# A rebuilt front of a patch-embedding, attention and routing kernel: paired images, folded projections, and a new order on every engine

**Trace summary.** How to read it: one execution, slowest core, us unless ns; L and a number is a source line. 1 busy time by engine, 2 the same in 40 slices (tenths; PEclk the granted TensorE clock), 3 DMA queues, 4 the chain that set the end, 5 groups by cost and what they waited for, 6 DMA issues and landing times.

```text
span 335.8 us, 7272 instructions
## 1 busy us (share of the span) xinstructions
PE 262.9 (78%) x2094; PEld 211.1 (63%) x2095; DVE 168.6 (50%) x637; ACT 135.8 (40%) x222; POOL 158.9 (47%) x187
## 2 busy tenths in 40 slices
PE   0298898997895997597897799879999999998000
PEld 0033347755574776487454698779999999997000
DVE  0404406065858596369846543335555555554056
ACT  1002427516540952442140154435555555552032
POOL 8100040040007777760774778735666666665330
PEclk9997999999999799699597899999999999999655
DMA  6999666076094944110100523633443343332533
GB/s 188 312 311 354 240 181 273 17 208 205 0 335 124 400 105 95 40 43 3 45 18 19 154 63 71 77 44 49 50 51 52 43 57 50 50 50 24 129 137 125
DMA packets 37318, 40.24 MB, mean 120 GB/s; under 512 B 11220, under 2 KB 31218, under 8 KB 36912
## 3 DMA queue, kind: packets, MB, share of 16 engines
q1 hardware_dynamic: 26528, 33.43, 32.6%
q0 software_dynamic: 8896, 5.63, 11.8%
q10 hardware_dynamic: 1872, 0.91, 1.1%
HBM read 27.99 MB, written 12.40 MB: 120 GB/s over the span
## 4 chain that ended last, share of the span: by engine, by line
PE 55%; DMA 14%; DVE 9%; SPq 9%; ACT 7%; issue 3%; POOL 1%; ACTq 1%; DVEq 0%; POOLq 0%
PE bank L1309 21%; PE bank L1316 9%; DMA wall<-in_xrim 6%; PE bank L1089 6%; PE bank L1110 5%; PE bank L1169 4%; DMA vblkT<-vT 3%; SPq L341 3%; SPq L348 3%; DMA wall<-sums_odd 2%; ACT vblk L594 2%; PE bank L1176 2%; PE bank L1096 1%; ACT kblk L656 1%; PE bank L1299 1%
## 5 line engine op out<-in xcount | busy, mean ns | idle before, releaser
L468 POOL DMA_INDIRECT lists<-rows,idx x64 | 63.0, 984 | 61.6 <-DVE idx L906 42.7
L1309 PE MATMUL bank<-kblk 128*128 128x128 f32 x640 | 79.6, 278 | 4.0 <-ACT kblk L656 2.6
L1309 PEld LDWEIGHTS bank<-kblk 128*128 128x128 f32 x640 | 75.5, 194 | 5.7 <-issue 4.8
L651 ACT ACTIVATE vblkT<-bank 128x512 f32<-128x512 f32 x40 | 23.9, 598 | 59.2 <-PE bank L1309 59.2
L1089 PE MATMUL bank<-wall,wconv 128*128 128x512 f32 (+1 forms) x64 | 33.5, 673 | 16.6 <-DMA wall<-in_xmain 15.1
L656 ACT ACTIVATE kblk<-wall 128x1024 f32 x40 | 42.2, 1056 | 7.8 <-issue 4.8
L1316 PE MATMUL bank<-wall,vblkT 128*128 x320 | 43.4, 279 | 0.7 <-DVE vblkT L980 0.7
L1316 PEld LDWEIGHTS bank<-wall,vblkT 128*128 128x128 f32 x320 | 39.5, 194 | 1.4 <-issue 1.1
L503 POOL DMA_INDIRECT sums_even<-kblk,ids x20 | 31.3, 1564 | 10.4 <-issue 4.5
L503 POOL DMA_INDIRECT sums_odd<-kblk,ids x20 | 31.2, 1562 | 9.7 <-issue 8.4
L1089 PEld LDWEIGHTS bank<-wall,wconv 128*128 128x128 f32 (+1 forms) x64 | 13.1, 214 | 32.2 <-issue 31.3
(11 more groups left out here) (196 smaller groups left out, 340.7 us busy)
## 6 DMA issues: line engine op xcount, KB each, us to landing
wall<-in_wexp SPq DMA_DIRECT2D x16, 768.0 KB, 7.7
wall<-in_xmain SPq DMA_DIRECT2D x3, 1536.0 KB, 9.0
kblk<-lists SPq DMA_DIRECT2D x40, 64.0 KB
wall<-in_taps SPq DMA_DIRECT2D x2, 960.0 KB, 8.6
wall<-in_xmain SPq DMA_DIRECT2D x2, 768.0 KB, 13.0
wall<-in_xrim SPq DMA_DIRECT2D x4, 384.0 KB, 13.5
sums_odd<-filler SPq DMA_DIRECT2D x1, 1088.0 KB, 6.4
kblk<-kT SPq DMA_DIRECT2D x32, 32.0 KB
```

What stands on the lines that cost most here:

```text
L468: pool.indirect_dma_start(out=lists, out_offset=bass.IndirectOffsetOnAxis(ap=idx[:, q, n:n + 1].bitcast(U32), axis=0), in_=rows[:, q * TPQ ...
L651: ac.activation(act[:, s, :], bank[2 * s][:, :], ACT.Silu).then_inc(act_ok, 1)
L1309: last = T.matmul(bank[2 * s + c8 // HC][:, c8 % HC * P:(c8 % HC + 1) * P], wcur[:, s, c8 * P:(c8 + 1) * P], xT[:, s, :], start=True, stop ...
```

**Timings so far.**

- median of 3 runs: 335.99 us (333.51 to 336.15)
- profiled execution, its own time / its span: 337.6 us / 335.8 us
- mean granted TensorE clock: 0.927
- busy: TensorE, VectorE, ScalarE, GpSimd: 78%, 50%, 40%, 47%
- first expert matmul starts / last ends: 185.7 us / 304.5 us

**Task.**

```
y   = conv16x16([x, x shifted right, left, down, up]) + conv_b       # 768*5 -> 128 for each patch
h   = (layernorm(y, eps 1e-3) * gamma + beta) @ dense_w + dense_b
q, k, v = split(h @ w_qkv.T), 8 heads of 16; attention among the 16 tokens of an image
h   = layernorm(h + softmax(q k^T / 4) v @ w_o.T)
# routing: softmax over 4 groups and over 4 experts in each group; the best two of each,
# the second only where the two sum to at most 0.9; weights renormalized; 16 experts
out = layernorm(h + sum_e weight_e * (silu(h @ W1[e]) * (h @ W3[e])) @ W2[e])
```

**Patch.** Convolution puts tokens on partitions directly (the data are the stationary side), its bias comes in as an added row, and the turn after it goes. The dense layer with gamma and beta is multiplied into the query, key and value weights once; the residual is made from the same normalized tile with folded weights, and its bias by one more matmul. Two neighbouring images share 32 rows of a scores tile: queries (and probabilities) of each stand in a padded pair, zeros in the other's half, and two matmuls accumulate, so that scores and context fill one bank and not two. Probabilities are not normalized; the context is. Keys and values are written interleaved into one buffer and spread by one DMA for each head, in quarters 0 and 1 half from SyncE's and half from GpSimd's queue. Softmax, norms and router have fewer VectorE steps. The four seeding adds come before the first scatter and not behind it. The fixed order of all engines and the assignment of PSUM banks are new, and 24 small matmuls run ahead of the first convolution.

```diff
-        TOKM, ATT = bank[1], bank[1]
-        VT, CTX = bank[2:4], bank[2:4]
-        SC, KB, VB = bank[4:6], bank[4], bank[5]
-        PT, X1T, CNT = bank[6], bank[6], bank[6]
-        NORM, H0T, LG, CTXT = bank[7], bank[7], bank[7], bank[7]
-
+        CONV = [bank[0], bank[1], bank[0], bank[0]]
+        ATT = bank[1]
+        VT = bank[2:4]
+        SC = bank[4]
+        KB = [bank[4], bank[5], bank[4], bank[4]]
+        CNT = bank[4]
+        PT, CTX, CTXT = bank[5], bank[5], bank[5]
+        NORM, VB = bank[6], bank[6]
+        X1T = bank[1]
+        LG, QB = bank[7], bank[7]
 
...
@@ -319,63 +316,57 @@
                 sp.dma_start(xcol[:, slot, 0:6, :], xmain[q]).then_inc(x_in[slot], 16)
                 sp.dma_start(xcol[0:RIM, slot, 6:8, :], xrim[q]).then_inc(x_in[slot], 16)
 
-            for dst, src in ((dw, dense_w), (wqkv, wqkv_t), (wo, wo_t)):
-                sp.dma_start(dst[:, :], src).then_inc(dma_c, 16)
-            load_x(1, 1)
-
             def load_experts(first, last):
                 for e in range(first, last):
                     sp.dma_start(wall[:, e * WEXP:(e + 1) * WEXP], wexp[e]).then_inc(w_in, 16)
 
-            load_experts(0, 2)
-            for q in range(2, NQ):
-                sp.wait_ge(conv_ok, q - 1)
-                load_x(q, q % 2)
...
             sp.wait_ge(filler_ok, 2)
             sp.dma_start(sums_odd.rearrange("(n p) d -> p n d", p=P),
                          filler[:, 0:D].unsqueeze(1).to_broadcast([P, TILES + 1, D])).then_inc(zeroed, 16)
             sp.dma_start(sums_even[TOKENS:TOKENS + P, :], filler[:, 0:D]).then_inc(zeroed, 16)
             sp.dma_start(lists[DUMMY:ROWS, :].rearrange("(n p) d -> p n d", p=P),
                          filler[:, :].unsqueeze(1).to_broadcast([P, 4, ROW])).then_inc(zeroed, 16)
+
+            def blocks(q):
+
+                sp.wait_ge(zeros, 1)
+                sp.wait_ge(k_ok, q + 1)
+                sp.wait_ge(v_ok, q + 1)
+                if q:
+                    sp.wait_ge(sc_ps, q)
+                    sp.wait_ge(vt_ps, 8 * q)
+                for h in range(HEADS // 2 if q < POOL_QUARTERS else HEADS):
+                    sp.dma_start(kvblk[DK * h:DK * (h + 1), IMG * h:IMG * (h + 1), :, :],
+                                 kvT[DK * h:DK * (h + 1), :, :, :]).then_inc(kv_in, 16)
+
...
+            blocks(1)
+            load_experts(3, 6)
+            blocks(2)
             load_experts(6, 8)
-
             sp.wait_ge(conv_ok, NQ)
             load_experts(8, 11)
             keep_rows(0)
-            blocks(2)
+            blocks(3)
             load_experts(11, E)
             keep_rows(1)
-            blocks(3)
             keep_rows(2)
...
+
+            pool.affine_select(out=before[:, :], in_=before[:, :], compare_op=ALU.is_ge, fill=0.0,
...
-            pool.memset(qT[:, QT:QT + IMG], 0.0).then_inc(zeros, 1)
-            pool.memset(pT[:, QT:QT + IMG], 0.0).then_inc(zeros, 1)
-            for q in range(POOL_BLOCKS):
+            pool.memset(kvflat[:, :], 0.0).then_inc(zeros, 1)
+            for a in range(2):
+                pool.memset(qpair[a][:, :, 1 - a, :], 0.0).then_inc(zeros, 1)
+                pool.memset(ppair[a][:, :, 1 - a, :], 0.0).then_inc(zeros, 1)
+
+            for q in range(POOL_QUARTERS):
+                pool.wait_ge(k_ok, q + 1)
                 pool.wait_ge(v_ok, q + 1)
-                pool.wait_ge(zeros, 2)
+                pool.wait_ge(zeros, 1)
                 if q:
+                    pool.wait_ge(sc_ps, q)
                     pool.wait_ge(vt_ps, 8 * q)
-                for h in range(HEADS):
-                    pool.dma_start(vblkT[DK * h:DK * (h + 1), h, :],
-                                   vT[DK * h:DK * (h + 1), :]).then_inc(vblk_pool, 16)
+                for h in range(HEADS // 2, HEADS):
+                    pool.dma_start(kvblk[DK * h:DK * (h + 1), IMG * h:IMG * (h + 1), :, :],
+                                   kvT[DK * h:DK * (h + 1), :, :, :]).then_inc(kv_pool, 16)
+            pool.wait_ge(zeroed, 48)
+            for n in range(4):
+                s = n % 2
+                if n > 1:
+                    pool.wait_ge(added[s], 16)
+                pool.indirect_dma_start(
+                    out=sums[s], out_offset=bass.IndirectOffsetOnAxis(
+                        ap=filler[:, ROW - 1:ROW].bitcast(U32), axis=0),
+                    in_=filler[:, 0:D], in_offset=None, bounds_check=TOKENS + P - 1,
+                    compute_op=ALU.add).then_inc(added[s], 16)
 
...
-            def conv_out(q):
-                ac.wait_ge(conv_ok, q + 1)
-                if q > 1:
-                    ac.wait_ge(ytok_ok, q - 1)
-                ac.activation(ycT[:, q % 2, :], CONV[q][:, :], ACT.Identity, bias=convb[:, 0:1]).then_inc(yct_ok, 1)
+            ac.wait_ge(taps_in[1], 16)
+            for dst, src in ((wo[:, :], wo_t), (wr[:, :], wroute),
+                             (br[:, :], broute.partition_broadcast(P))):
+                ac.dma_start(dst, src).then_inc(dma_c, 16)
+
+            def fold_dense():
+                ac.wait_ge(small_in, 80)
+                ac.activation(dwg[:, :], dw[:, :], ACT.Copy, scale=gam[:, 0:1]).then_inc(fold_ok, 1)
+                ac.wait_ge(fold_ps, 1)
+                ac.activation(dwgT, bank[7][:, 0:D], ACT.Copy).then_inc(fold_ok, 1)
+
+            def fold_projections():
+                ac.wait_ge(fold_ps, 2)
+                ac.activation(wf[:, 0:D], bank[6][:, 0:D], ACT.Copy, scale=SCALE)
+                ac.activation(wf[:, D:3 * D], bank[6][:, D:3 * D], ACT.Copy)
+                ac.activation(dbrow[:, :], bank[5][:, 0:D], ACT.Copy)
+                ac.activation(bf[:, 3:4], bank[4][:, 0:1], ACT.Identity, bias=dbcol[:, 0:1]).then_inc(fold_ok, 1)
+                ac.wait_ge(fold_ps, 3)
+                ac.activation(bf[:, 0:1], bank[4][:, 1:2], ACT.Copy, scale=SCALE)
+                ac.activation(bf[:, 1:3], bank[4][:, 2:4], ACT.Copy).then_inc(fold_ok, 1)
 
...
+                    last = ac.activation(yn[:, t, :], CONV[q][:, t * D:(t + 1) * D], ACT.Identity,
+                                         bias=shift[:, TPQ + t:TPQ + t + 1], scale=rstdb[:, TPQ + t:TPQ + t + 1])
                 last.then_inc(yn_ok, 1)
 
...
-                    last = ac.activation(x1[:, q * TPQ + t, :], res[:, t, :], ACT.Identity,
+            def attention_normed(q):
+                ac.wait_ge(stat_ok, q + 3)
+                for t in range(TPQ):
+                    last = ac.activation(x1[:, q * TPQ + t, :], ATT[:, t * P:(t + 1) * P], ACT.Identity,
                                          bias=shift[:, t:t + 1], scale=rstdb[:, t:t + 1])
...
             def normed(q):
                 ac.wait_ge(ynt_ok, q + 1)
-
-                ac.activation(yT[:, q % 2, :], NORM[:, :], ACT.Identity, bias=bet[:, 0:1],
-                              scale=gam[:, 0:1]).then_inc(yt_ok, 1)
-
...
+            def of_parity(b, a):
+                return b[:, :].rearrange("p (n a m) -> p n a m", a=2, m=IMG)[:, :, a, :]
 
             def queries_out(q):
                 ac.wait_ge(q_ps, q + 1)
-                ac.activation(qT[:, 0:QT], QB[:, :], ACT.Copy, scale=SCALE).then_inc(q_ok, 1)
+                for a in range(2):
+                    last = ac.activation(qpair[a][:, :, a, :], of_parity(QB, a), ACT.Identity, bias=bf[:, 0:1])
+                last.then_inc(q_ok, 1)
+
+            def probs_out(q):
+                ac.wait_ge(pt_ps, q + 1)
+                for a in range(2):
+                    last = ac.activation(ppair[a][:, :, a, :], of_parity(PT, a), ACT.Copy)
+                last.then_inc(pt_ok, 1)
...
+            def context_turned_out(q):
+                ac.wait_ge(ctxt_ps, q + 1)
+                ac.activation(ctxT[:, :], CTXT[:, :], ACT.Copy).then_inc(ctx_ok, 1)
+
+            fold_dense()
+            fold_projections()
             patch_normed(0)
-            conv_out(1)
             normed(0)
...
-            for q in range(NQ):
-                values(q, (0, 1))
-                if q:
-                    attention_normed(q - 1, range(TPQ))
-                else:
-                    values(q, (2, 3))
-                ac.wait_ge(sh_ok, q + 1)
-                ac.activation(sc[:, :, :], sc[:, :, :], ACT.Exp).then_inc(exp_ok, 1)
-                if q:
-                    values(q, (2, 3))
-                    x1_turned_out(q - 1)
-                values(q, (4, 5, 6, 7))
-                if q and q + 1 < NQ:
-                    patch_normed(q + 1)
-                if q:
-                    ac.wait_ge(lsh_ok, q)
-                    ac.activation(lex[:, :, :], lsh[:, :, :], ACT.Exp).then_inc(lex_ok, 1)
-                if q + 1 < NQ:
-                    normed(q + 1)
-                    embedded(q + 1)
-                if q == 1:
-                    conv_out(NQ - 1)
-                ac.wait_ge(pt_ps, q + 1)
-                ac.activation(pT[:, 0:QT], PT[:, :], ACT.Copy).then_inc(pt_ok, 1)
-                if q + 1 < NQ:
```

(445 more changed lines are left out.)

417 lines of the change are left out of this document (188 added, 229 removed).

**Forecast.** The start of the first expert matmul was to decide, with TensorE the limit up to there, with gaps: 43 + 91 + 29 = 163 us instead of 185.7, then an unchanged 150 us; 314 us in all, range 304 to 326.

**Effect.** New time over old: 0.961, so faster.

| | before | after |
|---|---|---|
| median | 335.5 us (333.5 to 336.2) | 322.0 us (320.8 to 324.0) |
| ratio, 95% interval | | 0.961 (0.955 to 0.968) |
| profiled span | 335.8 us | 320.4 us |
| mean granted TensorE clock | 0.927 | 0.902 |
| scores of quarter 0 start | 49.95 us | 41.7 us |

A forecast was written before the change was run, and what follows sets the result against it.

The forecast's parts named there:

- Step one: Front up to the scores of quarter 0: they start at about 43 us instead of 49.95, 7 us gained.
- the moved half: Half a convolution moved behind the first scores of quarter 0, said to cost the next stretch 4 us.
- Step two: First scores to logits of quarter 2: 91 us instead of 95.6, each quarter losing net about 2.5 us of matmul work.
- Step three: Logits of quarter 2 to first expert matmul: about 29 us instead of 40.2, 11 gained.
- The lists' share: VectorE's way from the logits of quarter 2 to the lists, about 8 us with the shorter router.
- TensorE's own order: After the normalized last quarter (13 us behind the logits), TensorE's last router, counts and dummies take 14 us more.
- The slower way: TensorE waits on block copies, ScalarE or VectorE, 6 us each quarter; clock falls, earlier start lost: 340 us; chance of slower 0.05.

**Why the prediction was right in direction and 8 us too low.**

**What decided the time.** The gain is 13.5 us, from 335.5 to 322.0 us, and its main cause is that the places of quarter 2 in the experts' lists are ready 14.2 us earlier, at 144.2 us and not 158.4. In the changed kernel the expert part hangs on these places by one chain: 16 scatters of GpSimd, the landing of the last, one tile load, a turn, 27.0 us in all. With 5.8 us of memsets put only between places and scatters, the first expert matmul came 5.6 us later (176.8 us) and the kernel took 327.6 us, 5.6 us more. Before the change two chains ran from the places and ended within 0.7 us of each other, 27.3 us behind them: the scatters' (the tile had landed at 184.3 us) and TensorE's own list of dummies, last router and counts (done at 185.0 us, last by 0.7). The new order has TensorE's list done at 163.1 us; what the start would be with the old list behind the earlier places was not tested. The part from the first expert matmul on is the same within 1 us.

**Where the 14.2 us come from.** By the marks, 8.3 us are the earlier first scores (41.7 us for 49.95), 1.6 us the stretch from there to the logits of quarter 2 (94.0 us for 95.6), and 4.4 us VectorE's way from these logits to the places (8.5 us for 12.9). Half a convolution moved from the first part into the second; with the whole of it put back ahead of the scores, the two parts are 5.2 and 4.5 us.

Of VectorE's 4.4 us about half is not the router's. Before the change three softmax passes of the next quarter stood among the router's steps, 3.0 us in all:

```profile
146.30 1.14 DVE ssum L787
147.47 0.56 DVE srec L789
148.05 1.22 DVE sc L791
```

After it, one pass of 0.7 us over the context does. With 4.4 us of small VectorE steps put back in each of the first three quarters, the places came 4.1 us later and the kernel took 327.4 us; the steps of quarters 0 and 1 cost nothing. With the doubled turns and softmax passes of unpaired images put back on TensorE and VectorE, the places came 4.8 us later and the kernel took 326.5 us. These two overlap with each other and with the three parts above, and are not to be added.

In the middle, from the first scores to the logits of quarter 2, TensorE's idle time fell from 15.4 to 8.9 us; its waits for the block copies of keys and values fell from 9.3 to 1.1 us. But its busy time rose from 80.3 to 85.2 us. What the folded projections, the token-major convolution, the fewer block copies and the new order are worth, and why the first scores start earlier, was not taken apart. One part of the change cost time: the reordered read of the values, 4.4 us at the places.

**Step one, the first scores of quarter 0 at 43 us instead of 49.95: right.** They start at 41.7 us. Part of that is bookkeeping, as was said with the forecast: half a convolution moved behind them. With the whole of it put back ahead of the scores they started at 44.7 us, and the kernel took 322.2 us, the same within what the runs can tell. The true head start is 5.2 us (49.95 to 44.7), and the moved half is worth nothing.

**Step two, 91 us from there to the logits of quarter 2: too low by 3.** The forecast took some 2.5 us of TensorE's work out of each quarter, let part of the gaps close and added 4 us for the moved half convolution. It took 94.0 us (41.7 to 135.7). The moved half was sized about right: with it put back ahead of the scores the stretch took 91.1 us. The rest of the sum was composed otherwise than forecast. By it TensorE's work falls by some 3.5 us (7.5 out of three quarters, 4 moved in) and the gaps close by about 1; measured, TensorE's busy time rose by 4.9 us (80.3 to 85.2) and its idle time fell by 6.5 (15.4 to 8.9). One reading was off: two turns were counted as gone from each quarter where one goes (0.66 us). That the two errors nearly cancel is luck. The term shown to be missing is a matmul that the forecast took as unchanged. The values now read their moving operand with a stride of 16 elements, 64 bytes, to put the place in the image ahead of the image. Its instructions take 1034 ns where the queries' take 600, so 1.71 us for one matmul instead of 0.86. In plain order, with ScalarE reordering as it reads PSUM at no cost, the stretch took 90.2 us and the places came 4.4 us earlier. The Trainium skill, in "SBUF — State Buffer", section "Door 1: The DMA port swizzle", says that each access that crosses to a new 16-byte line of SBUF pays a penalty, so that four float32 elements is as far as one can stride for free; the trace agrees for this read, 1034 ns against 592. The granted clock, which fell to half (0.50 from 75 to 80 us) after gaps of TensorE, was the rival cause. With three gaps filled by dummies it stayed at full speed there, the scores of quarter 2 came 2.3 us earlier, and the wait for ScalarE's normalized tile took most of it back: 0.9 us at the places, 322.3 us in all. The clock stayed low for a part of the second gap (0.66 from 107 to 115 us), so what all of the low clock cost is not shown. The turns of the value blocks also read their stationary tile at twice the stride of before, and their 122 and 128 instructions took 20.3 and 23.8 us of the stretch; what that cost in time was not tested.

**Step three, 29 us from these logits to the experts: the step that failed.** It took 35.5 us (135.7 to 171.2). The lists' share was right (8 us said, 8.5 measured). The chain behind them was counted as 16 scatters of 0.98 us, 15.7 us, and a tile load, for which 5.3 us were left. The scatters take 20.2 us, since GpSimd sits for 0.31 us between any two of them, 4.6 us in all; this was legible in the profile of before, as idle time put down to "issue" beside the busy time. That is most of the 6.5 us. The first scatter starts 0.8 us behind the places. From the last scatter's end (165.2 us) to the first expert matmul it is 6.0 us, 0.7 more than was left: the landing is over at 166.4 us, and only then does SyncE issue the load; the tile is turned at 170.3 us and the matmul follows at 171.2 us. The landing counts from the scatter's start (164.2 us) as 2.15 us, of which 1.2 us lie behind its end. The Trainium skill, in "DMA: Bandwidth & Descriptors", section "Anatomy of one DMA — SWDGE (gpsimd) path", gives a fixed cost of about 2 us for one DMA, mostly the wait for the write's receipt. The trace agrees with the size, 2.15 us from the scatter's start to its landing; it does not show the receipt's share. TensorE's own order was sized right (27 us of last quarter, router, counts and dummies behind the logits; 27.4 measured, done at 163.1 us), but the forecast held it to be about as late as the scatter chain, because that chain was too short. TensorE then waited 7.3 us for the tile, and the granted clock fell from 1.00 (157 to 163 us) to 0.50 (167 to 171 us).

**The range held** (304 to 326 us); the sum missed because two terms were short by 3 and 6.5 us, and the first was 1.3 us better than said. Measured, the four parts are 41.7, 94.0, 35.5 and 149.2 us, and the execution's time is 1.8 us above their sum. The slower way, waits of 6 us in line at every quarter, did not come; the only block wait of that kind on the chain is quarter 3's, eight issues of 0.6 us and a landing, from 117.0 to 123.7 us.

**What stays open.** The plain order of the values gave 4.4 us at the places and 3.9 us at the first expert matmul, but its four runs took 314.9, 319.8, 320.4 and 321.0 us: 1 to 2 us less than 322.0 in three of them and 7 in the fourth. The profile is of the 321.0 us run, so how much of the 3.9 us reaches the time is not shown.

**What to carry to other kernels.**

Follow the first result that the next stage needs through every hop, and cost a train of indirect DMAs by its period (busy plus the gap before the next), with the last landing and the dependent load behind it, not by the busy time. A saving in a ring of quarters counts where it stands on that chain: the same VectorE steps were free in two quarters and cost 4.1 of their 4.4 us in the last one that mattered. Look for the chain that ends second: before the change TensorE's own list ended within 0.7 us of the scatters', and shortening one of them alone may gain nothing. When a reorder is moved from one engine's output to another's input, look at the stride that is read: here ScalarE read PSUM with it for nothing, and TensorE paid double.

**What the runs showed of the hardware.**

- A float32 matmul with 512 moving columns read at a stride of 64 bytes took 1034 ns for each of its two instructions, in plain order 592 ns. TensorE's load of a stationary tile with a stride of 256 bytes took 247 ns, with half that stride 201 ns. Four such turns take 0.86 us in the changed kernel's chain and 0.72 us in the chain of before.
- ScalarE's activation from PSUM to SBUF took 687 ns for 512 columns in either order of the read. Before the change the copy that wrote in permuted order took 1.06 us.
- Indirect DMAs of 128 rows on GpSimd follow each other at 1.28 us: 0.98 us busy and 0.31 us between. The last of 16 had landed 2.15 us after its start, 1.2 us after its end.
- Filling three gaps of TensorE kept the granted clock at 1.00 around the first, where it had been 0.78 and then 0.50, and brought 0.9 us at the places of quarter 2 and nothing in the time (322.3 us): the next wait was for ScalarE's tile.
